# Score matmuls that contract over 128 rows, with rows 66 to 127 zeroed, in place of 66 rows

## The diff under test

The matmuls of both passes take 128 rows of `qz` and `kz`. Rows 64 to 127 of every slot are first zeroed on the chip: VectorE zeroes those of `kz[0]` as its first instruction, GpSimd those of `qz[0]` after the layer norm's factors, and those of slots 1 and 2 after the rotations. Each memset covers 64 partitions of 4096 floats. The DMA of zeros into rows 64 and 65 of `qz` goes for the first use of each slot, and the DMA of ones comes after the memsets.

```diff
-B_ROWS = HEAD_ROWS + 2
+MAX_ROWS = HEAD_ROWS + 2
...
-            def set_spare_rows(b):
+            def set_ones(b):
+                sp.wait_ge(s_blank[b], 2)
...
-                clear_max_rows(b)
...
             sp.wait_ge(s_zero, 2)
-            set_spare_rows(0)
-            set_spare_rows(1)
             store_parts(0)
             sp.wait_ge(s_parts[0], 32)
             stage(0, 0)
+            set_ones(0)
             store_parts(1)
             sp.wait_ge(s_parts[1], 32)
             stage(0, 1)
             stage(1, 1)
             stage(1, 0)
+            set_ones(1)
             place_negmax(0, 0)
             sp.wait_ge(s_vlog, NT)
             sp.wait_ge(s_rot, NT)
-            set_spare_rows(2)
+            set_ones(2)
             stage(2, 1)
...
                 pool.tensor_tensor(rstd[:, lo:hi], var_eps[:, lo:hi], minus_half[:, lo:hi], ALU.pow).then_inc(s_rstd, 1)
+            pool.wait_ge(s_rstd, len(LN_BATCHES) - 1)
+            link(pool.memset(qz[0][HEAD_ROWS:P].bitcast(F32), 0.0))
+            pool.sem_inc(s_blank[0], 1)
...
+            pool.wait_ge(s_rot, NT)
+            pool.wait_ge(s_const, CONSTS)
+            for b in range(1, SLOTS):
+                if b == SLOTS - 1:
+                    pool.wait_ge(s_vlog, NT)
+                    pool.wait_ge(s_qkT, NT)
+                for tile in (qz, kz):
+                    link(pool.memset(tile[b][HEAD_ROWS:P].bitcast(F32), 0.0))
+                    pool.sem_inc(s_blank[b], 1)
...
-                pe.matmul(bank[:, 0:width], head_rows(qz, g, j, i, B_ROWS), kz[g % SLOTS][0:B_ROWS, lo // HALF, j, 0:width],
+                pe.matmul(bank[:, 0:width], head_rows(qz, g, j, i, P), kz[g % SLOTS][0:P, lo // HALF, j, 0:width],
...
-                    last = pe.matmul(bank[:, a:b], head_rows(kz, g, j, kt, B_ROWS), qz[g % SLOTS][0:B_ROWS, lo // HALF, j, a:b],
+                    last = pe.matmul(bank[:, a:b], head_rows(kz, g, j, kt, P), qz[g % SLOTS][0:P, lo // HALF, j, a:b],
...
         @block.vector
...
+            dve.memset(kz[0][HEAD_ROWS:P].bitcast(F32), 0.0).then_inc(s_blank[0], 1)
```

More of the change, by code:

```diff
@@ L276, in build @@
         s_zero = sem("zeros_ready")
-        s_clear = [sem(f"spare_rows_set{b}") for b in range(SLOTS)]
+        s_blank = [sem(f"spare_rows_zeroed{b}") for b in range(SLOTS)]
+        s_clear = [sem(f"ones_and_zeros_placed{b}") for b in range(SLOTS)]
         s_zeroed = sem("scratch_zeroed")
@@ L387, in clear_max_rows @@
             def clear_max_rows(b):
-                sp.dma_start(qz[b][HEAD_ROWS:B_ROWS].bitcast(F32).rearrange("p c h (a n) -> p (c h a) n", n=2 * P),
-                             zero[HEAD_ROWS:B_ROWS, 0:2 * P].rearrange("p (a n) -> p a n", a=1)
+                sp.dma_start(qz[b][HEAD_ROWS:MAX_ROWS].bitcast(F32).rearrange("p c h (a n) -> p (c h a) n", n=2 * P),
+                             zero[HEAD_ROWS:MAX_ROWS, 0:2 * P].rearrange("p (a n) -> p a n", a=1)
                              .to_broadcast([2, HG * CT, 2 * P])).then_inc(s_clear[b], 16)
-            def set_spare_rows(b):
-                sp.dma_start(kz[b][HEAD_ROWS:B_ROWS].bitcast(F32).rearrange("p c h (a n) -> p (c h a) n", n=P),
-                             ones[HEAD_ROWS:B_ROWS, :].rearrange("p (a n) -> p a n", a=1)
+            def set_ones(b):
+                sp.wait_ge(s_blank[b], 2)
+                sp.dma_start(kz[b][HEAD_ROWS:MAX_ROWS].bitcast(F32).rearrange("p c h (a n) -> p (c h a) n", n=P),
+                             ones[HEAD_ROWS:MAX_ROWS, :].rearrange("p (a n) -> p a n", a=1)
                              .to_broadcast([2, HG * NT, P])).then_inc(s_clear[b], 16)
-                clear_max_rows(b)
             def zero_scratch():
@@ L436, in place_negmax @@
                 sp.wait_ge(s_neg, neg_order.index((g, c)) + 1)
-                sp.wait_ge(s_clear[g % SLOTS], 16 * (2 + g // SLOTS))
+                sp.wait_ge(s_clear[g % SLOTS], 16 * (1 + g // SLOTS))
                 for r, src in ((HEAD_ROWS, neg_hi), (HEAD_ROWS + 1, neg_lo)):
@@ L813, in max_scores @@
                         pe.wait_ge(s_staged[g % SLOTS][c], 16 * STAGE_DMAS * (g // SLOTS + 1))
-                    pe.wait_ge(s_clear[g % SLOTS], 16 * (2 + g // SLOTS))
+                    pe.wait_ge(s_blank[g % SLOTS], 2)
+                    pe.wait_ge(s_clear[g % SLOTS], 16 * (1 + g // SLOTS))
                 bank = a_free(("max", g, i, j, u))
-                pe.matmul(bank[:, 0:width], head_rows(qz, g, j, i, B_ROWS), kz[g % SLOTS][0:B_ROWS, lo // HALF, j, 0:width],
+                pe.matmul(bank[:, 0:width], head_rows(qz, g, j, i, P), kz[g % SLOTS][0:P, lo // HALF, j, 0:width],
                           start=True, stop=True).then_inc(s_ap, 1)
```

## What the kernel has to compute

```python
xn = _layernorm(x)
q = _apply_rope(einsum('bsd,hkd->bhsk', xn, wq.reshape(16, 16, 256)), sin, cos)   # k likewise, v without rope
scores = einsum('bhqk,bhsk->bhqs', q, k) / sqrt(16)
attn = softmax(where(causal, -inf, scores), axis=-1)
att = einsum('bhqs,bhsv->bqhv', attn, v).reshape(1, 1024, 256) @ wo.T

topk_w, topk_idx = top_k(softmax(xn @ gate_weight.T), 8)      # weights then divided by their sum
moe = sum over the 8 experts e of a row: topk_w * ((silu(xn @ w_gate[e]) * (xn @ w_up[e])) @ w_down[e])
out = x + att + moe
```

## Where the time went without the edit

| | |
|---|---|
| time of the profiled execution | 566.92 us |
| its span | 565.2 us |
| mean granted TensorE clock | 0.776 |
| busy, PE / DVE / ACT / POOL | 418.5 / 274.4 / 171.9 / 221.5 us |
| second pass, 66-row matmuls (L835) | 192, 91.1 us, mean 527 ns |
| first pass, 66-row matmuls (L816) | 192, 85.9 us, mean 536 ns |
| `pv` matmuls, 128 rows by 32 columns (L857) | 384, 57.3 us |

### Its profile

The page is one execution under the profiler, slowest core; times in us unless marked ns, Lnnn a source line. Parts: engine busy times, 40 slices in busy tenths (PEclk is TensorE's granted clock), DMA queues, the critical chain, the costliest instruction groups (busy, mean ns, idle before and its releaser), DMA issues.

```text
span 565.2 us, 9442 instructions
## 1 busy us (share of the span) xinstructions
PE 418.5 (74%) x2230; PEld 271.4 (48%) x2234; DVE 274.4 (49%) x1082; ACT 171.9 (30%) x413; POOL 221.5 (39%) x189
## 2 busy tenths in 40 slices
PE   4969679921120599999999998978888897888920
PEld 2435245510000354654454453767777776777710
DVE  5745977300010344676473040646556665556625
ACT  1222002300000232543265466223333333333310
POOL 3640000777775000000000000177777777777840
PEclk9988555555555555875596799999999999999975
DMA  5188738333333006000000005799999999999998
GB/s 170 46 278 209 162 90 315 117 128 128 129 128 118 1 1 151 1 2 2 1 2 1 1 1 150 243 258 292 297 297 281 301 299 288 281 286 297 305 258 271
DMA packets 72614, 93.05 MB, mean 165 GB/s; under 512 B 8654, under 2 KB 62606, under 8 KB 72590
## 3 DMA queue, kind: packets, MB, share of 16 engines
q1 hardware_dynamic: 46414, 61.69, 35.0%
q0 software_dynamic: 16032, 22.29, 18.8%
q10 hardware_dynamic: 10144, 8.79, 4.8%
HBM read 58.92 MB, written 33.46 MB: 163 GB/s over the span
## 4 chain that ended last, share of the span: by engine, by line
PE 39%; issue 14%; DMA 13%; another core or an unknown queue 11%; DVE 10%; POOL 8%; ACT 2%; ACTq 1%; SPq 1%; POOLq 1%; DVEq 0%
PE ps L835 10%; PE ps L816 10%; PE ps L857 8%; POOL y_acc L612 7%; DMA y_acc<-att_raw,dst 7%; PE ps L838 2%; DVE ps L1138 2%; DMA probs<-y_acc 2%; DVE mx_low L1141 2%; PE ps L761 1%; DMA qk_parts<-probs 1%; PE ps L750 1%; ACT probs L668 1%; PE ps L948 1%
## 5 line engine op out<-in xcount | busy, mean ns | idle before, releaser
L612 POOL DMA_INDIRECT y_acc<-att_raw,dst x90 | 139.8, 1553 | 227.2 <-ACT att_raw L714 196.7
L668 ACT ACTIVATE probs<-ps 128x128 f32<-128x128 f32 (+3 forms) x192 | 87.1, 491 | 200.1 <-PE ps L838 119.6
L835 PE MATMUL ps<-qz,kz 66*128 66x128 f32 (+3 forms) x192 | 91.1, 527 | 46.2 <-ACT probs L668 28.0
L816 PE MATMUL ps<-kz,qz 66*128 66x512 f32 (+3 forms) x192 | 85.9, 536 | 28.3 <-DVE mx_low L1141 16.9
L948 PE MATMUL ps<-att,probs 128*96 128x128 f32 x720 | 94.2, 273 | 4.3 <-issue 3.2
L601 POOL DMA_INDIRECT slots<-rows,slot_i x64 | 61.9, 966 | 83.8 <-DVE rows L1076 64.6
L948 PEld LDWEIGHTS ps<-att,probs 128*96 128x96 f32 x720 | 87.4, 163 | 14.6 <-issue 7.4
L835 PEld LDWEIGHTS ps<-qz,kz 66*128 66x128 f32 x192 | 49.0, 260 | 93.5 <-issue 49.8
L1138 DVE CUSTOM_DVE_ANT_0 ps<-ps,mask_qk 128x512 f32<-128x512 f32 (+3 forms) x128 | 61.3, 504 | 56.0 <-remote 28.3
L1141 DVE TENSOR_REDUCE mx_low<-ps 128x1 f32<-128x512 f32 x64 | 44.2, 690 | 73.3 <-PE ps L816 45.0
L955 PE MATMUL ps<-probs,hidden_sb 96*128 96x256 f32 x180 | 59.4, 411 | 27.5 <-DVE hidden_sb L1228 19.8
(11 more groups left out here) (138 smaller groups left out, 301.4 us busy)
## 6 DMA issues: line engine op xcount, KB each, us to landing
probs<-w_gu SPq DMA_DIRECT2D x96, 192.0 KB
v_aug<-slots SPq DMA_DIRECT2D x96, 160.0 KB
probs<-w_down ACTq DMA_DIRECT2D x88, 96.0 KB
y_acc<-zero SPq DMA_DIRECT2D x12, 384.0 KB, 4.0
qk_parts<-probs SPq DMA_DIRECT2D x4, 1024.0 KB, 6.0
qz<-qk_parts SPq DMA_DIRECT2D x16, 256.0 KB, 7.0
probs<-y_acc SPq DMA_DIRECT2D x3, 1024.0 KB, 8.6
kz<-qk_parts SPq DMA_DIRECT2D x8, 256.0 KB, 5.0
```

What stands on the lines that cost most here:

```text
L612: pool.indirect_dma_start(y_acc[u][:, :], bass.IndirectOffsetOnAxis(ap=dst[u][:, 0:1], axis=0), y_sb[u], None, compute_op=ALU.add).then_in ...
L668: act.activation(probs[:, step % 2, j, lo:hi], ps[:, B_BANKS[n % len(B_BANKS)], lo % HALF:(hi - 1) % HALF + 1], ACT.Exp, scale=DK ** -0.5) ...
L816: pe.matmul(bank[:, 0:width], head_rows(qz, g, j, i, B_ROWS), kz[g % SLOTS][0:B_ROWS, lo // HALF, j, 0:width], start=True, stop=True).then ...
L835: last = pe.matmul(bank[:, a:b], head_rows(kz, g, j, kt, B_ROWS), qz[g % SLOTS][0:B_ROWS, lo // HALF, j, a:b], start=True, stop=True, skip ...
```

## On the chip

Change in run time: -4.5%.

The kernel after takes 538.35 us, the median of 10 runs (535.55 to 541.75); beside it the kernel before took 570.21 us (561.54 to 585.25, 10 runs). The ratio of the undisturbed runs is 0.955, with a 95% interval of 0.950 to 0.960: faster by 4.5%. (The plain medians give 538.35 / 570.21 = 0.944, because some launches of the kernel before were granted a lower clock and took longer; the ratio leaves them out.) The profiled execution took 539.71 us, its span is 537.6 us and its mean granted clock 0.860, against 566.92, 565.2 and 0.776.

A forecast was written before the change was run, and what follows sets the result against it. The prediction took attention from 184 to 340 us as bound by TensorE, and TensorE by its clock, mostly 1.2 GHz. It summed 569.4 - 40 + 2 to about 531 us, range 512 to 567.

The forecast's parts named there:

- filling the contraction rows: Score matmuls, 184 to 340 us: leaving 62 of 128 rows unused was the suspect for the low clock; the change fills them.
- Idleness is not what keeps the clock low: Attention, 184 to 340 us: TensorE is busy for all but 0.2 of 43 us, yet at clock 0.50 to 0.54.
- The comparison with the first 28 us: Head of the kernel: 128-row matmuls run at 1.00 while TensorE is busy for only 19.51 us.
- "about 40" us: Attention, 184 to 340 us: 21 plus up to 27 us less, together 48, taken as about 40 since VectorE starts to limit.
- "+ 2" us: Early memsets: VectorE's delays it by about 1 us, that of `qz[0]` the first rotation by 1 to 2 us more.
- the size of a memset: Six added memsets of 4096 floats per partition: 3.6 us each, four of them free in GpSimd's 64.57 us of idling.
- The stall by the scatters: From 115 to 184 us: goes with the scatters and stays, though it may begin some us earlier.

## Afterwards

### Why the prediction was right

The forecast was 569.4 - 40 + 2 = 531 us: 40 us less because TensorE, no longer held at 1.2 GHz, would run attention at 2.4 GHz, and 2 more for the memsets that come before it. It came out as 538.35 us, for that cause; both terms were taken too favourably. In the profiles attention took 33.1 us less, the end of the stall before it came 1.5 us later and the expert tiles behind it took 4.0 us more, 27.6 us in all.

**The main cause is the granted clock, and filling the contraction rows raises it.** Before, score matmuls over 66 rows kept TensorE busy for 14.00 of 14 us at a granted clock of 0.50 (1.2 GHz). After, over 128 rows, attention from 199.2 to 319.3 us ran at 1.00 (2.4 GHz). The mean over attention behind the scatters went from 0.71 to 0.97 and its length from 161.6 to 128.5 us. With all memsets, waits and moved DMAs kept but 66 rows in the matmuls, the kernel took 579.4 us (0.773 in its profile), beside 572.53 us for the kernel before; so the gain is that of the rows alone. The change fills the rows of both operands at once, and whether the loaded or the streamed operand matters wasn't separated.

**"Idleness is not what keeps the clock low" held, for attention behind the scatters.** There the stretches with the lowest clock were the busiest ones. In the kernel with 128 rows in the first pass alone, 14 us that held only the 66-row second pass, `pv` and mask matmuls were granted 0.50 with TensorE busy for 14.00 us; while the first pass still ran, 260 to 274 us, it was granted 1.00 with 13.45 us. In the stall, where TensorE mostly waits, 128 rows change nothing: 0.50 in both kernels. The Trainium skill ("TensorE: Matmul & The Clock Gate", Part 1) lets the clock rise with sustained busyness of TensorE. By that rule, attention before should have run at 2.4 GHz where TensorE never idled; these stretches disagree, and the measurement decides.

**The comparison with the first 28 us was weak.** The forecast took as a second sign that 128-row matmuls run at 1.00 there although TensorE is busy for only 19.51 us. Up to 15 us the 128x512 matmuls of the projections took 1059 ns each, behind it 597 ns, about what `pv` took at 0.50 (1062 ns) and at 1.00 (604 ns); so the 1.00 that the profile shows for the first 15 us is doubtful. From 15.5 to 28 us TensorE was busy for 11.47 of 12.50 us. This stretch says nothing against idleness.

**Unused rows alone don't decide the level.** The kernel before, with 66 rows in both passes, was at 1.00 in 230.6 to 247.4 us, in 281.8 to 302.0 us and for the last 14.4 us of attention. With 128 rows in the first pass alone, the last 14.4 us of attention were at 1.00 as well, with the same kinds of matmuls that had been at 0.50 from 288 to 302 us: 66-row scores, `pv` and mask. With 128 rows in both passes the high clock lasts through all of attention; what lifts it in those stretches of 66 rows wasn't isolated.

**No faster matmul at the same clock.** A rival reading, that 128 rows are quicker in themselves, is refuted by equal lengths. The kernel before, in 283 to 297 us, at 1.00:

```profile
L835 PE MATMUL ps<-qz,kz 66*128 66x512 f32 x12 | 5.7, 474 | 0.0
L816 PE MATMUL ps<-kz,qz 66*128 66x512 f32 x9 | 3.9, 433 | 0.0
...
L857 PE MATMUL ps<-probs,v_aug 128*32 128x512 f32 x16 | 2.1, 604 | 0.0
```

The kernel after, in 226 to 283 us, at 1.00:

```profile
L851 PE MATMUL ps<-qz,kz 128*128 128x512 f32 x41 | 18.4, 474 | 0.3
L832 PE MATMUL ps<-kz,qz 128*128 128x512 f32 x27 | 11.4, 440 | 0.2 <-DVEq L1147 0.2
...
L873 PE MATMUL ps<-probs,v_aug 128*32 128x512 f32 x76 | 10.2, 604 | 0.0
```

474 ns is 474 ns with 66 or 128 rows, `pv` is 604 ns in both, and the weight loads of the second pass take 193 ns in both. The kernel before at 0.50, in 254 to 268 us:

```profile
L835 PE MATMUL ps<-qz,kz 66*128 66x512 f32 x9 | 6.3, 747 | 0.0
L816 PE MATMUL ps<-kz,qz 66*128 66x512 f32 x8 | 5.2, 700 | 0.0
L857 PE MATMUL ps<-probs,v_aug 128*32 128x512 f32 x8 | 1.9, 1062 | 0.0
```

**The gain was taken too large: "about 40" us, measured 33.1.** The forecast multiplied each stretch by its clock, to 48 us, and took off 8 because VectorE would start to limit. By the same rule attention behind the scatters holds 161.6 x 0.71 = 115 us of full-clock time before, but 128.5 x 0.97 = 125 us after, so the rule overstates the gain by some 10 us. Part of that is idleness: TensorE idled for 161.6 - 157.25 = 4.4 us before and for 128.5 - 120.38 = 8.1 us after, 3.7 us more, where the forecast allowed 8. Part is that the pace of the matmuls doesn't quite double. From the start of one 512-column score matmul to the start of the next instruction it was 0.58 us at 0.50 (263.78 to 264.36 us before) and 0.32 us at 1.00 (202.96 to 203.28 us after), 0.55 of it. Some 92 us of attention before ran at 0.50, so 0.05 of that, an estimate of 4.6 us, is missing. (The recorded lengths in the tables above shrink less, to 0.57 to 0.63, but matmuls overlap, and their length is not their pace.) Beside these 10 us, the first 8.4 us behind the stall still ran at 0.50 with 128 rows, which by the same rule costs 4 us.

**The additions were taken too small: "+ 2" us.** The forecast gave VectorE's memset about 1 us and GpSimd's on `qz[0]` 1 to 2 us more. The first rotation on GpSimd started at 13.50 us before, at 17.58 us after, and at 14.49 us with GpSimd's memset moved ahead: VectorE's cost 1.0 us, as said, and GpSimd's 3.1. The last rotation went from 33.55 to 37.47 us, and the first scatter from 99.39 to 102.67 us. With 66 rows and all additions kept the first scatter came at 104.42 us and attention ended 5.0 us later than before; in the time of the whole kernel the additions are not measured as closely (anything from 0.5 to 13 us, by the launch of the kernel before that one compares with). The forecast had the size of a memset right (3.6 us said, 3.51 and 3.47 measured), and four of them did fall into GpSimd's idle time. What it missed is that the one on `qz[0]` also held up VectorE: an instruction on `rows` that takes 0.41 us took 3.24 us while that memset ran, and the rotations behind it slid. The Trainium skill ("SBUF — State Buffer", SBUF: two separate sides) describes a pair of ports that VectorE, in some of its modes, and GpSimd each hold exclusively for a whole instruction. This trace agrees in that VectorE's instruction ended at 17.54 us, 0.14 us after the memset; in which mode it ran, the trace doesn't show. With the same memset at 2.94 us, where GpSimd waits anyway, the instruction took 0.41 us again, the first scatter came at 97.90 us in place of 102.67, and the kernel took 534.4 us.

The forecast also put the DMA of ones at nothing. It now goes behind the DMAs of `qz` and `kz`, and in the kernel after the first score matmul waits for it (start, us, what, from the chain of work that ended last):

```profile
39.82 4.79 DMA kz<-ones
```

That matmul starts 7.2 us behind the last rotation (44.7 and 37.5 us), where it was 6.7 us in the kernel before (40.2 and 33.5 us), so the estimate is 0.5 us.

**The stall by the scatters stayed,** as said, but it didn't begin earlier, as the forecast held possible: the scatters started 3.3 us later, and the stall ended at 190.8 us against 189.3. The higher clock around its start (0.73 against 0.50 in 85 to 115 us) may have given back part of the lost head; that isn't shown.

**What stays open: the expert tiles took 218.3 us in place of 214.3.** The change doesn't touch them; clock (0.95), busy times and counts are equal. The same stretch took 215.8 us with 66 rows and all additions kept, 217.3 to 217.7 us with 97 rows, with 96 and with the second pass at 128, 218.9 us with the first pass at 128, and 221.5 us with the moved memset, there at a clock of 0.92. The excess builds up over all 90 scatter-adds. Every profile with a shorter attention has it, which speaks for more than chance, but there is one profile of each kernel, and the cause stays open.

### What to carry to other kernels

Where a profile shows TensorE busy without a break at a granted clock of 0.50, look at how much of the array its matmuls fill before looking for idle time. Contraction rows that are zero on both sides cost no matmul time here. With all additions in place, 66 rows took 579.4 us, 96 rows 549.1 us and 128 rows 538.35 us; 128 rows in one of the two interleaved passes did about as much as 96 in both (545.59 and 546.3 us). Place the memsets that make the padding where their engine waits anyway and where VectorE isn't working from SBUF: 3.5 us of GpSimd in the wrong place cost the start of the scatters 4.8 us. The 66-row matmuls also ran at 1.00 in some stretches, so expect less than the whole stage to gain.

### What was not expected

- Zeros do it. The added rows hold zeros in both operands, and the clock rises all the same.
- The response isn't in proportion. With 66 rows and all additions the kernel took 579.4 us and with 128 rows 538.35 us; 96 or 97 rows, or 128 rows in one pass of two, already took it to between 545.25 and 549.1 us.
- The kernel before varies with the clock that it is granted from launch to launch, 560.65 us at 0.788 and 595.65 us at 0.726 beside each other; the kernel after stayed within 535.55 to 541.75 us, at 0.852 to 0.863. The kernel whose clock is low in places has the less steady time.
- GpSimd's memset of `qz[0]` at 2.94 us ran beside VectorE's of `kz[0]` at 1.73 us, and neither was longer for it (3.51 and 3.47 us, as in the kernel after, where they ran apart), whereas the same GpSimd memset stretched VectorE's scaling of `rows` from 0.41 to 3.24 us.
